# Cross attention: output projection after the second value group, transpose of the maxima between the halves of the next key projection, key halves in swapped banks

### Which function is being tuned?

```python
def _L0_xattn_ref(queries, keys, values, mask, Wq, Wk, Wv, Wo):
    q = jnp.einsum('bsd,hdk->bhsk', queries, Wq)
    k = jnp.einsum('bsd,hdk->bhsk', keys, Wk)
    v = jnp.einsum('bsd,hdk->bhsk', values, Wv)
    attn = jnp.einsum('bhsk,bhtk->bhst', q, k) / jnp.sqrt(jnp.asarray(DK, q.dtype))
    attn = jnp.where(mask == 0, -jnp.inf, attn)
    p = jax.nn.softmax(attn, axis=-1)
    o = jnp.einsum('bhst,bhtk->bhsk', p, v)
    o = o.transpose(0, 2, 1, 3).reshape(queries.shape[0], queries.shape[1], -1)
    return jnp.einsum('bsd,ed->bse', o, Wo)
...
x = x + _L0_xattn_ref(_layernorm(x, axis=-1), ctx_1024, ctx_1024, mask_SxS2_ik0, ...)
```

### What does the change do?

The output projection of the previous sequence moves from behind head 15 to behind head 10. The transpose of the maxima moves from the end of a sequence's program into the next one's, between the two halves of the key projection. The halves swap banks (half 0 in KV+1, half 1 in KV), and each waits for its own bank: half 0 for maximum 14, half 1 for maximum 15; the value tiles' waits follow. VectorE adds the residual before it makes the shift.

```diff
--- before.py
+++ after.py
@@ -970,26 +970,26 @@
                                          norm_t[:, d, :], start=d == 0, stop=d == KD - 1)
                 last.then_inc(pe_q, 1)
 
-            def project_k(m, p):
+            def project_k(m, p, ks=range(KD)):
                 n = at(m, p)
                 pe.wait_ge(p_clo, n + 1)
-                if n >= 2:
-                    pe.wait_ge(v_max, NH * (n - 1))
                 if n == 1:
                     pe.wait_ge(act_v, NC)
-                for k in range(KD):
+                for k in ks:
                     cols = slice(k * P, (k + 1) * P)
+                    if n >= 2:
+                        pe.wait_ge(v_max, NH * (n - 1) - 1 + k)
                     for d in range(KD):
-                        last = split_product(psum[:, KV + k, 0:CP], w_hi[:, 0, d, cols], w_lo[:, 0, d, cols],
+                        last = split_product(psum[:, KV + 1 - k, 0:CP], w_hi[:, 0, d, cols], w_lo[:, 0, d, cols],
                                              ctx_hi[p][:, d, :], ctx_lo[p][:, d, :], d == 0, d == KD - 1)
                     last.then_inc(pe_k, 1)
 
             def project_v(m, p, c):
                 n = at(m, p)
                 if c < 2 and n == 0:
-                    pe.wait_ge(v_klo, c + 1)
+                    pe.wait_ge(v_klo, KD - c)
                 elif c < 2 and has(m, p, 1):
-                    pe.wait_ge(v_klo, KD * (n + 1) + c + 1)
+                    pe.wait_ge(v_klo, KD * (n + 2) - c)
                 elif c < 2:
                     pe.wait_ge(v_max, NH * n)
                 else:
@@ -1102,7 +1102,11 @@
                 prv = after(m, p, -1) if has(m, p, -1) else None
                 aft = after(m, p, 2) if has(m, p, 2) else None
                 if aft:
-                    project_k(*aft)
+                    project_k(*aft, [0])
+                if prv:
+                    max_transpose(m, p)
+                if aft:
+                    project_k(*aft, [1])
                     norm_transposes(*aft)
                 scores(m, p, 0)
                 if aft:
@@ -1143,11 +1147,9 @@
                     head(8 + 2 * g)
                     if g == 1 and not nxt:
                         routing.rank(pe, 6, psum[:, KV + 1, :])
+                    if g == 1 and prv:
+                        project_out(*prv)
                 head(15)
-                if prv:
-                    project_out(*prv)
-                if nxt:
-                    max_transpose(*nxt)
 
             pipeline(pe, prologue, sequence)
             last = (SEQS // 2 - 1, 1)
@@ -1178,7 +1180,7 @@
                     act.wait_ge(pe_k, KD * n + k + 1)
                     if has(m, p, -1):
                         act.wait_ge(k_out, 32 * n)
-                    act.copy(k_hi[:, k, :], psum[:, KV + k, 0:CP]).then_inc(act_khi, 1)
+                    act.copy(k_hi[:, k, :], psum[:, KV + 1 - k, 0:CP]).then_inc(act_khi, 1)
 
             def queries_high(m, p):
 
@@ -1338,7 +1340,7 @@
                     dve.wait_ge(act_khi, KD * n + k + 1)
                     if has(m, p, -1):
                         dve.wait_ge(k_out, 32 * n)
-                    dve.tensor_tensor(k_lo[:, k, :], psum[:, KV + k, 0:CP], k_hi[:, k, :].bitcast(F32), ALU.subtract
+                    dve.tensor_tensor(k_lo[:, k, :], psum[:, KV + 1 - k, 0:CP], k_hi[:, k, :].bitcast(F32), ALU.subtract
                                       ).then_inc(v_klo, 1)
 
             def queries_low(m, p):
@@ -1421,9 +1423,10 @@
                     routing.positions(dve, 6)
                 if nxt:
                     maxima(*nxt, range(NH))
-                    place_shift(*nxt)
                 if prv:
                     residual(*prv)
+                if nxt:
+                    place_shift(*nxt)
                 routing.vector_late(dve, at(m, p), x_res, v_x2)
 
             pipeline(dve, prologue, sequence)
```

### Where does the old version spend its time?

The page is one execution under the profiler, slowest core; times in us unless marked ns, Lnnn a source line. Parts: engine busy times, 40 slices in busy tenths (PEclk is TensorE's granted clock), DMA queues, the critical chain, the costliest instruction groups (busy, mean ns, idle before and its releaser), DMA issues. The chain is left out here.

```text
span 1301.3 us, 28020 instructions
## 1 busy us (share of the span) xinstructions
PE 1161.9 (89%) x9931; PEld 944.5 (73%) x9931; DVE 839.4 (65%) x2750; ACT 585.2 (45%) x1202; POOL 406.2 (31%) x352
## 2 busy tenths in 40 slices
PE   4888988898976999999999999999999537999992
PEld 2565765566554888888888888888888426999992
DVE  5878777866845567767777776877767332444441
ACT  2555555554531544554554454455444212444440
POOL 1133333332342212211332322232331522344442
PEclk9999999999996999999999999999999858999997
DMA  4899980000007697787779778778866379444444
GB/s 127 181 202 194 199 162 1 1 1 1 1 1 166 146 224 190 193 203 176 187 201 234 190 194 229 161 198 222 215 178 156 94 264 355 75 76 81 76 65 121
DMA packets 171532, 193.19 MB, mean 148 GB/s; under 512 B 56569, under 2 KB 158918, under 8 KB 171334
## 3 DMA queue, kind: packets, MB, share of 16 engines
q1 hardware_dynamic: 150886, 169.78, 52.7%
q0 software_dynamic: 12304, 14.10, 6.7%
q10 hardware_dynamic: 8208, 7.53, 2.1%
HBM read 126.94 MB, written 94.37 MB: 170 GB/s over the span
## 5 line engine op out<-in xcount | busy, mean ns | idle before, releaser
L1359 DVE CUSTOM_DVE_ANT_0 scored<-psum_c,bias_row 100x362 f32<-100x362 f32 x512 | 263.2, 533 | 89.8 <-PE psum_c L1016 80.1
L1205 ACT ACTIVATE probs<-psum_c 121x800 f32<-121x800 f32 (+1 forms) x192 | 160.9, 838 | 75.1 <-PE psum_c L1041 75.1
L1016 PE MATMUL psum_c<-keys,queries 96*100 96x362 f32 x512 | 177.0, 375 | 8.7 <-DMA queries<-query_turn 7.2
L1037 PE MATMUL psum_c<-queries,keys 96*121 96x256 f32 (+1 forms) x768 | 160.4, 290 | 0.0
L294 PE MATMUL psum_m<-u_t,w_in 128*128 128x400 f32 x320 | 129.6, 538 | 23.5 <-DVE acc L529 23.4
L1041 PE MATMUL psum_c<-shift,shift_w 116*121 116x400 f32 (+1 forms) x384 | 133.3, 347 | 0.8 <-DVE shift L1368 0.8
L2028 POOL DMA_INDIRECT acc_scratch<-y,x x57 | 88.2, 1547 | 143.4 <-DMA acc_scratch<-y,x 112.1
L1037 PEld LDWEIGHTS psum_c<-queries,keys 96*121 96x121 f32 (+1 forms) x768 | 129.7, 183 | 1.7
L1016 PEld LDWEIGHTS psum_c<-keys,queries 96*100 96x100 f32 x512 | 82.9, 167 | 47.1 <-DVE row_max L1359 28.6
L1278 POOL TENSOR_TENSOR ctx_lo<-ctx_raw,ctx_hi 128x724 fp32r<-128x724 f32 x32 | 55.9, 1747 | 170.2 <-ACT ctx_hi L1169 170.2
L294 PEld LDWEIGHTS psum_m<-u_t,w_in 128*128 128x128 f32 x320 | 58.3, 198 | 60.7 <-DVE acc L529 27.3
(11 more groups left out here) (222 smaller groups left out, 2629.3 us busy)
## 6 DMA issues: line engine op xcount, KB each, us to landing
keys<-key_turn SPq DMA_DIRECT2D x96, 362.0 KB, 5.6
slot_scratch<-in_empty SPq DMA_DIRECT2D x3, 8643.0 KB, 95.6
w_f<-split_scratch SPq DMA_DIRECT2D x8, 2048.0 KB, 17.4
key_turn<-k_hi SPq DMA_DIRECT2D x32, 362.0 KB, 4.9
key_turn<-k_lo SPq DMA_DIRECT2D x32, 362.0 KB, 6.3
ctx_raw<-in_ctx_t SPq DMA_DIRECT2D x32, 361.0 KB, 6.2
queries<-query_turn SPq DMA_DIRECT2D x192, 50.0 KB, 6.0
ws_raw<-in_w SPq DMA_DIRECT2D x16, 512.0 KB, 7.2
```

Source lines behind the costliest of these rows:

```text
L1016: pe.matmul(psum[0:L, KV + (h + 1) % 2, 0:CP], queries[p][:, r, j * L:(j + 1) * L], keys[p][:, r, :], start=True, stop=True).then_inc(pe_m ...
L1037: pe.matmul(out[:, QW * j:QW * (j + 1)], keys[p][:, 2 * g + j, cols], queries[p][:, 2 * g + j, :], start=j == 0, stop=False)
L1205: act.activation(probs[pr][0:rows, c, :].rearrange("p (a b) -> p a b", b=2 * L), score_pairs(psum[0:rows, first:first + 2, :].rearrange("p ...
L1359: dve.tensor_tensor_reduce(out=scored[h % 2][:], in0=psum[0:L, KV + (h + 1) % 2, 0:CP], in1=bias_row[:], scale=1.0, scalar=-3e38, op0=ALU. ...
```

### How long did it take before?

| what | value |
|---|---|
| time, median of 3 runs | 1302.62 us (1300.61 to 1303.26) |
| time of the profiled execution | 1303.46 us |
| its span | 1301.3 us |
| mean granted TensorE clock over the span | 0.953 |
| 500 to 800 us, in the cross attention: PE busy | 299.16 us |
| same stretch: DVE busy | 219.93 us |
| 430 to 1050 us: VectorE's waits for the products of the maxima | 71.5 us |
| wait of the transposes' weight loads for the last maximum, 430 to 1050 us | 15.6 us, 31 times |

### What was expected?

TensorE was taken to set the pace, so its waits decide. Last maxima 2 us, value tiles and shift 7 us, top-two sequences 1 us: 10 us, shaded to 8, giving 1310.5 us, range 1301 to 1316.

### Did it help?

The edit cost 1.6% of the run time.

The changed kernel takes 1323.18 us (median of 4, 1321.51 to 1326.44) against 1302.68 us (4 runs, 1300.61 to 1303.26) before: ratio 1.0163, 95% interval 1.014 to 1.0186. It is 20.5 us slower, and above the range. The profiled execution is the longest of the four, 1326.44 us, 3.3 us above the median; its span is 1324.4 us and its mean granted clock 0.947.

The account below looks back on a forecast made before the run.

Parts of the forecast that it names:

- TensorE's waits for the last maxima: At heads 11 to 15 and the first key half, with the output projection moved up: +2 us over 30 sequences, give or take 4.
- the first value tile's wait for both low key parts: At the first value tile, with the later shift: 1.0 us in seven sequences, perhaps 1 us more in six with top-two search.
- the waits at the end of an ordinary sequence: Head 15 waits 0.25 us, first key half 0.35 us, 0.6 us in all, against 0.5 us of waits removed.
- the later shift: On VectorE, the shift waits for a transpose behind half a key projection: 0.7 us later, measured from the key projection's start.
- The side on which the forecast saw its risk: Heads less bound by maxima, transpose hidden: 0.4 us gained in 30 sequences against 5 us lost, about 1296 us; faster 0.14.

### Why was the prediction wrong?

Forecast were 1310.5 us (10 us slower, shaded to 8) with a range up to 1316 us; measured were 1323.2 us, 20.5 us slower. The direction was right. The forecast named two mechanisms. The first, TensorE's waits for the last maxima once the output projection no longer stands behind head 15, is there but was sized far too small: 2 us were forecast, about 10 us measured. The second, the first value tile's wait for both low key parts, came out at 6 us where 8 were forecast. A third place, the last two sequences, was left out.

**The main cause is the move of the output projection.** It was 0.77 us of TensorE work with nothing to wait for, between head 15 and the transpose, and VectorE worked on the last two maxima meanwhile. Moved alone in the old kernel it costs 21.8 us (1325.5 against 1303.7 us); put back alone in the changed kernel it leaves 1301.7 us, ratio 0.9988 to before. In between the heads it covers nothing that needed it: the one wait that it takes away there is 0.17 us at head 13, and 0.18 us come back at head 15.

**The step that failed is the size of the waits at the end of an ordinary sequence.** The forecast reckoned 0.25 us ahead of head 15 (for maximum 13) and 0.35 us ahead of the first key half (for maximum 14) against 0.5 us of waits that go, so that the key projection would begin within 0.1 us of where it did: +2 us over 30 sequences. Head 15's weight load waited 0.18 us, but the key half's waited 0.60 us (0.47 us, if 0.13 us are taken off for the product before it, as the forecast did with the old wait). From the second value group to the key half the changed kernel needs 4.93 us and the old one 4.73 us: +0.20 us. Head 14 came 0.68 us later behind that value group (3.83 against 3.15 us), where 0.77 us of moved work less the saved wait of 0.17 us would be 0.60, and maximum 14 did not follow directly on maximum 13: VectorE idled 0.15 us for head 14's product. The transpose between the key halves, which the forecast put at nothing, adds 0.12 us (2.06 against 1.94 us from the key projection's first weights to the norm transposes behind it). With 0.02 us elsewhere these make the 0.34 us by which an ordinary sequence is longer: about 10 us over all sequences where 2 were forecast. This is the larger part of the miss.

**The value tiles' wait was right in its cause and its size in one sequence, but not in its count.** Forecast: the first value tile, now over the bank of the second key half, waits for both low key parts, which come later because the shift waits for the transpose; 1.0 us in seven sequences, and perhaps 1 us more in six with the top-two search. Measured: the tile's weights wait 0.99 us where row copies and positions come first, in five sequences, 0.46 us in one, and 0.25 us in six with the top-two search (the last of these behind the 29 measured periods); 6.0 us of the periods. With the output projection put back the wait is still 6.6 us in 11 sequences, so it belongs to the swapped banks and the later shift. Against before, the low parts end 0.72 us later after the norm transposes (3.75 against 3.03 us), which is the later shift; the rest is the wait for both parts instead of one. The banks and the later shift were not tried one without the other.

**The last two sequences were left out.** They have no key projection, so there is no half for the transpose to hide behind: it waits 0.99 us for the last maximum instead of 0.48, and the scores wait again 0.61 us for the shift, as before. With the old order at these two boundaries alone the changed kernel took 1319.0 us, 4.2 us less. About 1.4 us of that are waits, by an estimate. The rest goes with a higher granted clock (0.54 in the last 15 us of scores in the changed kernel's trace, 0.83 in the last 10 us here), but that the clock is its cause was not shown.

The sum: 9.9 us in every sequence (29 x 0.34), 6.0 us at the value tiles and 4.2 us in the last two sequences make 20.1 of the 20.5 us. The first two terms come from one trace of each kernel and the third from medians, so that they meet so closely is partly luck.

The side on which the forecast saw its risk, that the transpose would be hidden and 0.4 us gained in each sequence, is real, but only with the output projection where it was: there each ordinary sequence is 0.29 us shorter.

### What carries over to other kernels?

Before moving a piece of work that waits for nothing, look at what runs on the other engines beside it: here 0.77 us of TensorE work hid most of the two last reductions on VectorE, and the move cost 21.8 us although TensorE's work stayed the same. When a wait is split in two, each half needs its own cover, and the boundaries at the ends of a pipeline, where the cover is missing, must be priced by themselves. When buffers swap owners, list every later user of each buffer: a tile that waited for the first of two results may now wait for both.

### What did the runs show of the hardware?

The same waits came with different granted clocks. Two kernels each had two stops of 0.99 us for the last maximum, each followed by one of 0.61 us for the shift, at the end of the attention: the changed one, and the old one with only the output projection moved. In the first TensorE was granted 0.54 of full speed on average for the last 15 us of scores, in the second 1.00 for the last 10 us. The changed kernel with the old order at the last two boundaries had stops of 0.49 us and was granted 0.83 in its last 10 us. What brings the long fall stays open.

The four executions of the changed kernel spread over 4.9 us (1321.51 to 1326.44), and four of the old one with the projection moved over 5.4 us (1324.28 to 1329.64). Those with the old order at the last two boundaries spread over 1.1 us, but 13 of the old kernel, whose stops there are 0.48 us, over 4.7 us (1300.73 to 1305.44). So the longer stops alone do not explain the spread, and that the clock makes it was not shown.

One wait can look different from two sides. Ahead of the key half the weight loads show 0.60 us put down to "issue"; the products show 0.38 us put down to VectorE's maximum, and with the output projection put back behind head 15 the wait was gone.
